# Folding mirrored row chunks while they are made: two image layers on eight cores

## The chip, the cores and the metric

One Trainium2 chip. The program runs on 8 of its cores, each of which computes one image of a batch of 8; nothing is exchanged between them. The metric is the device time of the slowest core in microseconds.

## The reference

Each image has 128 channels and 128 x 128 pixels, in fp32. The kernel computes two layers. Cut to what matters:

```python
# layer 0
e = conv3x3_depthwise(x + polar_fields, conv_w) + conv_b
xf = layernorm_over_channels(e) * ln_g + ln_b
q, k, v = relu(xf @ q_w.T), relu(xf @ k_w.T), xf @ v_w.T     # 8 heads of 16
context = einsum('bhnd,bhne->bhde', k, v)
out = einsum('bhnd,bhde->bhne', q, context) / clip((q * k.sum(-2)).sum(-1), 1e-6)
x1 = out @ proj_w.T + proj_b + x
# layer 1, on x1
q, k, v = W_qkv @ x1                                          # channel attention, 8 heads
out_s = W_proj_s @ (softmax(q @ k.T * scale_s) @ v + conv3x3_depthwise(v, W_dw))
xf = rfft2(x1, norm='ortho')
s = W_ff2 @ gelu(W_ff1 @ x1)
out_f = W_proj_f @ irfft2(xf * rfft2(s, norm='ortho'), norm='ortho')
gate_f, gate_s = sigmoid(W_gsf @ out_s + b_gsf), sigmoid(W_gfs @ out_f + b_gfs)
return x1 + out_s * gate_s + out_f * gate_f
```

## The kernel before

Every engine has a program of its own, written out by hand; semaphores tie them together. A helper `skewed` takes a list of (lag, stage) pairs and, in iteration i, calls each stage for chunk i - lag in the order of the list. So the lists set the order of the work on each engine, and an engine runs its list strictly in that order. A chunk is 4 image rows of 128 pixels (512 columns of 128 channels); there are 32 chunks (`STEPS`). All tiles live in SBUF: two planes of one image each (`plane_a`, which has a frame of zeros round it, and `plane_b`), a ring of slots of one chunk (`ring`, called `ring_r` where it is written rounded), and eight banks of PSUM (`bank`).

First stage (layer 0 up to the context). The depthwise convolution of x is done in pairs of chunks: ScalarE makes a seed from one tap (`make_seed`, L846), VectorE adds seven taps (`add_tap`, L1083, eight rows at a time; the first pair as 14 half taps, `first_taps`, L1098), and TensorE adds the center tap, the polar fields and subtracts the channel mean (`center`, L611 to L614). ScalarE squares and sums (`square_up`, L854, root in L858), VectorE normalizes (`normalize`, L1135), TensorE turns the chunk (`turn_normed`, L623), makes k, q (L632, L639) and adds to the context (L645). ScalarE's relu writes q into `plane_b` (`finish_q`, L876). VectorE takes the first tap of pair n+1 ahead of the last tap of pair n. GpSimd loads the polar fields of a chunk when the one four back is centered (L1341).

Second stage (the rest of layer 0, and the parts of layer 1 that need all of x1). TensorE per iteration: `read_out` (L664, q times context, from `plane_b`), `turn_out` (L673), `project`, `turn_x1` (L690), `make_ff1`, `add_gram` (L706), `make_s` (L716). VectorE: `divide`, `cut_out`, `add_x` (L1174), `cut_gram` (L1202), `save_s` (L1180). ScalarE: `copy_out`, two copies of turned x1 (`copy_x1_t`, L898 and L900), gelu (L906), `round_x1` (L891). SyncE stores x1 and its rounding rest to DRAM and the turned x1 through a transfer into `plane_b` (L528); s goes into `plane_a`. The products that need more than one rounding are split in three (`mm_split`, L575 to L577).

Third stage (Fourier transforms, 32 groups of 4 channels). VectorE folds the upper and lower image half of x1 and of s into sum and difference (`fold`, L1005 and L1006, four operations per group), TensorE transforms the columns (L728, eight products), ScalarE and VectorE sort real and imaginary parts (`split`, `split_up_s`), TensorE transforms the rows (L739), ScalarE copies the spectrum of x1 (`copy_spec`), VectorE multiplies (L1280), GpSimd combines (`pack`), TensorE goes back along the rows (L748, L749), ScalarE writes the group into `plane_b` (L940). A few softmax steps are strewn in between.

Fourth stage. v of layer 1 (`make_v`, split in three), its convolution on VectorE (L1070, seven taps per pair, after a seed by ScalarE), the way back along the columns (`columns_back`, L795, whose weights come by a transfer from `plane_b` into a ring slot, L558), the projections (L812, L813), gates on ScalarE, the last sums on VectorE and GpSimd.

Of the kernel before, what the change touches and what calls it, by code (L numbers as in the profile page):

```python
# [24 lines left out]
ROWS = 4  # L25
# [26 lines left out]
WHOLE = ["q0", "k0", "v0", "q1", "k1", "proj_s", "ff2", "gate_sf"]  # L52
SPLIT = ["gate_fs", "proj0", "ff1", "proj_f", "v1"]
# [108 lines left out]
def conv_seq_kernel(nc, x, w, squares_d, head_of_d, head_cols_d, patches_d, parity_d, out):  # L162
    ctx = ExitStack()
    with ctx:
# [45 lines left out]
        x1_low_d = nc.dram_tensor("x1_low_scratch", (STEPS, 128, CHUNK), F32, kind="Internal").ap()  # L210
# [44 lines left out]

        def gram_parts(t): return 0 + 2 * (t % 2)
        def out_low(t): return 16 + t % 2
# [4 lines left out]
        def x1_t(t): return 26 + t % 2  # L262
        def out_high(t): return 28 + t % 2
        def gelu(t): return 30 + t % 2


        def fold_x(t): return 0 + t % 2
        def fold_s(t): return 2 + t % 2
# [10 lines left out]
        def x1_low_in(t): return (34, 35, 32, 33, 34, 35, 18, 19)[t] if t < 8 else 34 + t % 2  # L279
        def x1_again(t): return 4 + t % 2  # L280
        def y_in(t): return 6 + t % 2
# [15 lines left out]
        def chunk_of(t):  # L297
            q = t // 4
            return (q * 2, q + 16, q * 2 + 1, 31 - q)[t % 4]

        def place_of(t):
            q = t // 4
            return (q * 2, 31 - q, q * 2 + 1, q + 16)[t % 4]


# [77 lines left out]
        x1_t_done = stage("x1_t_done")  # L383
# [4 lines left out]
        s_done = stage("s_done")  # L388
        folded_x = stage("folded_x")
        folded_s = stage("folded_s")  # L390
# [9 lines left out]
        x1_rounded = stage("x1_rounded")  # L400
# [27 lines left out]
        weights_chain = sem("weights_chain")  # L428
        gram_chain = sem("gram_chain")
# [13 lines left out]
        x1_t_saved = [sem(f"x1_t_saved{i}") for i in range(2)]  # L443
        x1_low_stored = [sem(f"x1_low_stored{i}") for i in range(4)]
        x1_loaded = [sem(f"x1_loaded{i}") for i in range(4)]
        x1_low_loaded = [sem(f"x1_low_loaded{i}") for i in range(4)]
        x1_reloaded = [sem(f"x1_reloaded{i}") for i in range(2)]
        y_staged = [sem(f"y_staged{i}") for i in range(2)]
# [12 lines left out]


# [18 lines left out]
        n_setup = 2 + (len(VECTORS) - 1) + 2 + len(WEIGHTS)  # L481

        nat = plane_b[:, H - len(WEIGHTS):H, :]

        @block.sync
        def _(sp):
# [12 lines left out]
            load_rows(slice(0, ROWS + 1), x_first)  # L499
            load_rows(slice(ROWS + 1, PIECE + 1), x_in[0])  # L500
# [4 lines left out]
            for i, name in enumerate(WEIGHTS):  # L505
                sp.dma_start(nat[:, i, :], w[name]).then_inc(loads, 16)
# [64 lines left out]
        def _(pe):  # L571
# [17 lines left out]
            def prepare(t):  # L589

                if t:
                    return
# [828 lines left out]
```

## Time and profile before

| | us |
|---|---|
| median of 3 runs (842.03 to 894.75) | 842.75 |
| the profiled execution | 842.03 |
| its span, slowest core (837.5 to 840.5 over the cores) | 840.5 |
| TensorE busy | 724.3 |
| VectorE busy | 731.8 |
| ScalarE busy | 436.3 |
| GpSimd busy | 350.0 |

The profiled execution's time is 1.5 us above its span, for what lies around the first and the last instruction. Busy time is a sum over the whole span; the engine that sets the pace changes from stage to stage.

### The profile page before, as it was taken

Reading aid. Unit: us, or ns where it says so; the run is one execution under the profiler, and the core shown is the slowest. Engines: PE = TensorE matmul, PEld = TensorE weight load, DVE = VectorE, ACT = ScalarE, POOL = GpSimd, SP = SyncE. Lnnn points to the kernel's source line nnn. Section 1 sums busy time; section 2 is a strip of 40 time slices with the busy share of each in tenths; the row PEclk is TensorE's granted clock in tenths of the full one; section 3 lists DMA queues with packets and bytes.
Section 4 is the critical chain, followed back from the end, with each engine's and each line's share of the span. In section 5 each row is a group of like instructions: output and inputs, shape, how many; then the busy total and the mean of one; then the engine's idle time right before and its main releaser. Section 6 shows DMA issues by size and latency. Waiting matters only on the chain.

```text
span 840.5 us, 15956 instructions; the slowest of 8 cores (837.5 to 840.5 us)
## 1 busy us (share of the span) xinstructions
PE 724.3 (86%) x4479; PEld 592.9 (71%) x4479; DVE 731.8 (87%) x1018; ACT 436.3 (52%) x1000; POOL 350.0 (42%) x288
## 2 busy tenths in 40 slices
PE   0489999999799999987989899999888788788775
PEld 0478988888589999976878788888545445454443
DVE  2989999994388888877999999996999999999995
ACT  1157666676265656643444444444755545456333
POOL 1001110110033223213555555565177877779776
PEclk9989999999899999997999999999999999999999
DMA  7881122220034445453000000002645546545233
GB/s 175 203 207 44 47 51 52 51 52 1 1 144 184 177 163 188 164 189 101 2 1 2 1 1 1 2 1 55 195 152 188 187 134 200 168 153 173 88 114 100
DMA packets 61700, 86.45 MB, mean 103 GB/s; under 512 B 6568, under 2 KB 24624, under 8 KB 61616
## 3 DMA queue, kind: packets, MB, share of 16 engines
q1 hardware_dynamic: 57008, 77.05, 28.5%
q0 software_dynamic: 4608, 8.39, 4.2%
q8 instruction: 40, 0.66, 0.3%
q14 instruction: 44, 0.36, 0.2%
HBM read 43.47 MB, written 25.17 MB: 82 GB/s over the span
## 4 chain that ended last, share of the span: by engine, by line
PE 47%; DVE 35%; issue 14%; DMA 2%; ACT 1%; DVEq 1%; SPq 0%; ACTq 0%
DVE ring L1070 12%; DVE ring L1006 6%; PE bank L612 4%; DVE ring L1280 4%; PE bank L664 4%; DVE ring L1005 4%; PE bank L645 3%; PE bank L632 3%; PE bank L614 3%; PE bank L639 3%; PE bank L716 3%; PE bank L575 3%; PE bank L577 3%; PE bank L576 3%; PE bank L706 2%
## 5 line engine op out<-in xcount | busy, mean ns | idle before, releaser
L1070 DVE SCALAR_TENSOR_TENSOR ring<-plane_a,taps,ring 128x1024 f32<-128x1024 f32 x112 | 201.6, 1810 | 6.1 <-ACT ring L965 2.1
L1083 DVE SCALAR_TENSOR_TENSOR ring<-plane_a,taps,ring 128x1024 f32<-128x1024 f32 x105 | 132.8, 1277 | 5.8 <-PE bank L614 3.9
L1350 POOL TENSOR_TENSOR ring_r<-ring,ring_r 128x512 fp32r<-128x512 f32 x31 | 39.9, 1288 | 141.3 <-ACT ring_r L891 141.3
L575 PE MATMUL bank<-ring_r,weights_high 128*128 128x512 f32 x160 | 87.2, 545 | 12.3 <-DVE ring L1308 9.0
L1341 POOL DMA_DIRECT2D ring_r<-in_patches x32 | 17.1, 536 | 168.0 <-PE bank L614 167.1
L728 PE MATMUL bank<-squares,ring 128*128 128x128 f32 x512 | 70.2, 284 | 13.7 <-DVE ring L1273 10.3
L728 PEld LDWEIGHTS bank<-squares,ring 128*128 128x128 f32 x512 | 63.4, 196 | 18.0 <-issue 17.9
L1383 POOL TENSOR_TENSOR ring<-ring 128x512 f32<-128x512 f32 x31 | 66.6, 2150 | 21.9 <-DVE ring L1308 21.9
L739 PE MATMUL bank<-ring,squares 128*128 128x260 f32 x256 | 67.2, 408 | 8.9 <-DVE ring L1280 8.7
L1362 POOL TENSOR_TENSOR ring<-ring 128x260 f32<-128x260 f32 x32 | 25.5, 798 | 110.0 <-DVE ring L1280 110.0
L1374 POOL TENSOR_TENSOR ring<-ring 128x512 f32<-128x512 f32 x31 | 53.6, 1730 | 37.9 <-ACT ring L982 34.4
L812 PE MATMUL bank<-plane_a,mix 128*128 128x512 f32 x64 | 38.1, 680 | 30.5 <-DVE ring L1070 30.5
L576 PE MATMUL bank<-ring_r,weights_low 128*128 128x512 f32 x160 | 63.8, 399 | 0.0
L577 PE MATMUL bank<-ring_r,weights_high 128*128 128x512 f32 x160 | 63.7, 398 | 0.0
L1377 POOL TENSOR_TENSOR ring<-ring 128x512 f32<-128x512 f32 x31 | 60.6, 1955 | 6.6 <-POOL ring L1374 6.6
L739 PEld LDWEIGHTS bank<-ring,squares 128*128 128x128 f32 x256 | 48.4, 199 | 20.1 <-issue 13.5
L989 ACT ACTIVATE ring<-bank 128x512 f32<-128x512 f32 x32 | 19.1, 598 | 75.5 <-PE bank L813 75.5
L575 PEld LDWEIGHTS bank<-ring_r,weights_high 128*128 128x128 f32 x160 | 31.2, 195 | 37.9 <-issue 36.3
L612 PE MATMUL bank<-ring,plane_a 128*128 128x128 f32 x256 | 57.0, 305 | 0.0
L1280 DVE TENSOR_TENSOR ring<-ring,bank 128x260 f32<-128x260 f32 x128 | 45.8, 420 | 7.6 <-ACT ring L934 5.2
L854 ACT ACTIVATE ring<-bank 128x128 f32<-128x128 f32 x128 | 33.6, 277 | 33.2 <-PE bank L614 33.2
L748 PE MATMUL bank<-squares,ring 128*128 128x128 f32 x256 | 50.1, 278 | 0.3
(161 smaller groups left out, 1953.8 us busy)
## 6 DMA issues: line engine op xcount, KB each, us to landing
ring<-x_scratch SPq DMA_DIRECT2D x64, 256.0 KB, 3.4
ring_r<-in_patches POOLq DMA_DIRECT2D x32, 256.0 KB, 3.0
x_scratch<-ring SPq DMA_DIRECT2D x32, 256.0 KB, 2.0
plane_b<-ring SPq DMA_DIRECT2D x32, 256.0 KB, 2.3
x_low_scratch<-ring_r SPq DMA_DIRECT2D x32, 256.0 KB, 2.4
ring_r<-x_low_scratch SPq DMA_DIRECT2D x32, 256.0 KB, 2.7
ring<-plane_b SPq DMA_DIRECT2D x32, 256.0 KB, 2.5
out<-ring SPq DMA_DIRECT2D x32, 256.0 KB, 3.2
```

What stands on the lines that cost most here:

```text
L575: mm(out, left[0], right[1], start=True, stop=False)
L576: mm(out, left[1], right[0], start=False, stop=False)
L577: return mm(out, left[0], right[0], start=False, stop=True)
L612: mm(o, plane_a[:, t * ROWS + k + PE_TAP // 3, PE_TAP % 3:PE_TAP % 3 + W], ring[:, center_tap, 0:128], start=False, stop=False)
L728: last = mm(bank[:, i, k * 128:(k + 1) * 128], flat(slot)[:, k * 128:(k + 1) * 128], square("col_fwd"), start=True, stop=True)
L739: last = mm(bank[:, 2 + i, 0:4 * KW], square(m), ring[:, slot, 0:4 * KW], start=True, stop=True)
L1070: ins = v.scalar_tensor_tensor(out=eight(slots), in0=tap_rows(t // 2, own[m]), scalar=taps[:, own[m]:own[m] + 1], in1=eight(slots if m els ...
L1083: v.scalar_tensor_tensor(out=eight(parts(n)), in0=tap_rows(n, own[m]), scalar=taps0[:, own[m]:own[m] + 1], in1=eight(parts(n) if m else se ...
L1280: last = v.tensor_tensor(ring[:, prod(t, i), 0:4 * KW], ring[:, spec_x(xs), 0:4 * KW], bank[:, ss, 0:4 * KW], ALU.mult)
L1374: g.tensor_tensor(flat(base(t)), flat(out_s(t)), flat(gate_s(t)), ALU.mult).then_inc(pool_chain, 1)
L1377: g.tensor_tensor(flat(base(t)), flat(base(t)), flat(x1_again(t)), ALU.add).then_inc(base_done, 1)
L1383: g.tensor_tensor(flat(y_out(t)), flat(y_out(t)), flat(base(t)), ALU.add).then_inc(y_done, 1)
```

## The change

- In the second stage the chunks are taken in mirrored pairs, from the middle of the image outwards (`chunk_of`), so that two neighbouring steps hold rows h and 127 - h. When the second of a pair is turned, VectorE adds it to the first straight from PSUM (`pair_x`, `pair_s`) and GpSimd subtracts (`odd_x`, `odd_s`). ScalarE keeps copies for that (`turned_x1`, and a new `keep_s`). The results stand in the planes by channel and then row (`plane_x`, `plane_s`), and `columns` takes its weights from there. The folds of the third stage are gone, and the transfers into `plane_b`.
- q goes to DRAM in the first stage and comes back chunk by chunk (`store_q`, `load_chunk`); x is loaded a second time, since s now lies in `plane_a`.
- turn_x1 waits for VectorE's two readers of bank 4 (`gram_low_done`, `x_pair_read`).
- v of layer 1 is one fp32 product instead of three rounded ones; the rounding rest of x1 is no longer stored and loaded, and `round_x1_in` is gone.
- `columns_back` loads its weights from `plane_x` itself, one channel per element at 512 bytes distance; `stage_y` is gone. VectorE clears the frame of `plane_a` again.
- Start: conv_b and parity are loaded from GpSimd's queue, two of the ten squares first and the others later, the patch products stand behind the first seven half taps, the weights are turned after the second centering and copied by ScalarE (`keep_weights`).
- ScalarE's lags in the first stage are 7, 5 and 7 for scale_shift, square_up and k/q where they were 9, 7 and 9; make_seed keeps 2. The last two k come before the last two q.

```diff
-WHOLE = ["q0", "k0", "v0", "q1", "k1", "proj_s", "ff2", "gate_sf"]
-SPLIT = ["gate_fs", "proj0", "ff1", "proj_f", "v1"]
+WHOLE = ["q0", "k0", "v0", "q1", "k1", "proj_s", "ff2", "gate_sf", "v1"]
+SPLIT = ["gate_fs", "proj0", "ff1", "proj_f"]
...
         def chunk_of(t):
-            q = t // 4
-            return (q * 2, q + 16, q * 2 + 1, 31 - q)[t % 4]
+            return HALF // ROWS + t // 2 if t % 2 else HALF // ROWS - 1 - t // 2
+        plane_x = plane_b[:, :, :].rearrange("p a b -> p (a b)").rearrange("p (c h) -> p c h", h=H)
...
+            def load_chunk(t):
+                done(sp, read_made, t, 4)
+                moved(sp, q_stored, chunk_of(t))
+                sp.dma_start(flat(q_in(t)), q_d[chunk_of(t)]).then_inc(q_loaded[t % 4], 16)
+                done(sp, x1_done, t, 4)
+                sp.dma_start(flat(x_in_b(t)), image_rows(x, chunk_of(t))).then_inc(x_reloaded[t % 4], 16)
...
-            skewed([(4, store_x1), (6, save_x1_t), (6, store_x1_low)])
+            skewed([(0, store_q)])
+            skewed([(4, store_x1), (0, after(4, load_chunk))])
...
             def turn_x1(t):
                 done(pe, x1_done, t)
-                done(pe, gram_high_done, t, 1)
+                done(pe, gram_low_done, t, 1)
+                x_pair_read(pe, t - 1)
...
             def make_v(t):
-                mm_split(bank[:, v_bank(t), :], (high("v1"), low("v1")), (rounded(x1_in(t)), rounded(x1_low_in(t)))
-                         ).then_inc(v_made, 1)
+                mm(bank[:, v_bank(t), :], weight("v1"), flat(x1_in(t)), start=True, stop=True).then_inc(v_made, 1)
...
             def columns_back(t):
-                    last = mm(bank[:, 1, k * 128:(k + 1) * 128], flat(y_in(t))[:, k * 128:(k + 1) * 128],
+                    last = mm(bank[:, 1, k * 128:(k + 1) * 128], plane_x[:, :, t * ROWS + k],
                               square("col_inv"), start=True, stop=True)
...
-            skewed([(9, last_two_at_once(scale_shift)), (7, square_up), (2, make_seed), (9, finish_k), (9, finish_q)])
+            skewed([(7, last_two_at_once(scale_shift)), (5, square_up), (6, keep_weights), (2, make_seed), (7, finish_k),
+                    (7, before(STEPS - 2, finish_q))])
...
             def copy_x1_t(t):
                 done(act, x1_turned, t)
-                done(act, gram_low_done, t, 2)
-                moved(act, x1_t_saved, t, 2)
-                op(flat(x1_t(t)), bank[:, 4, :], ACT.Copy).then_inc(x1_t_done, 1)
                 done(act, gram_added, t, 2)
                 op(rounded(gram_parts(t)), bank[:, 4, :], ACT.Copy).then_inc(gram_high_done, 1)
+                if t < STEPS - 1:
+                    done(act, odd_x_done, t // 2, 2)
+                    op(by_channel(flat(turned_x1(t))), by_row(bank[:, 4, :]), ACT.Copy).then_inc(x1_t_kept, 1)
...
-            skewed([(1, copy_out), (3, copy_x1_t), (4, make_gelu), (2, round_x1)])
+            skewed([(1, copy_out), (3, copy_x1_t), (5, before_last(keep_s)), (4, make_gelu), (2, round_x1)])
...
+            def pair_x(t):
+                if t % 2:
+                    done(dve, gram_high_done, t)
+                    done(dve, x1_t_kept, min(t, STEPS - 2))
+                    held, new = by_channel(flat(turned_x1(t - 1))), by_row(bank[:, 4, :])
+                    v.tensor_tensor(rows_for(plane_x, t, 0), held, new, ALU.add).then_inc(even_x_done, 1)
...
-            skewed([(0, divide), (0, clear_edges), (1, cut_out), (2, add_x), (3, at_end(cut_last_x1)), (4, cut_gram),
-                    (5, save_s), (4, at_end(fold_first_x))])
+            skewed([(0, divide), (1, cut_out), (2, add_x), (3, at_end(cut_last_x1)), (3, pair_x), (3, cut_gram),
+                    (4, at_end(clear_edges)), (5, pair_s)])
...
-            skewed([(0, after(2, fold_up_x)), (0, fold_up_s), (1, split_up_s), (2, multiply), (0, softmax)])
+            skewed([(1, split_up_s), (2, multiply), (0, softmax), (1, at_end(clear_frame))])
```

ScalarE in the first stage, before: from the seed of pair 3 to the seed of pair 4. L846 is the seed (x_in3 is the piece of x that pair 3 reads), L865 scales and shifts a chunk, L854 with L858 squares and roots one (chunks 2 and 3 here), L871 and L876 take k and q.

```order
L846 ACTIVATE ring<-plane_a,taps 128x1024 [waits x_in3,conv0]
L865 ACTIVATE ring<-bank,vectors 128x512 [waits normed]
L854 ACTIVATE ring,sumsq<-bank 128x128 [waits centered,normed_t]
L854 ACTIVATE ring,sumsq<-bank 128x128 x3
L858 ACTIVATE std<-sumsq,eps 128x4 [waits ln_chain]
L871 ACTIVATE ring<-bank 128x512 [waits k_made]
L876 ACTIVATE plane_b<-bank 128x512 [waits q_made]
L865 ACTIVATE ring<-bank,vectors 128x512 [waits normed]
L854 ACTIVATE ring,sumsq<-bank 128x128 [waits centered,normed_t]
L854 ACTIVATE ring,sumsq<-bank 128x128 x3
L858 ACTIVATE std<-sumsq,eps 128x4 [waits ln_chain]
L846 ACTIVATE ring<-plane_a,taps 128x1024 [waits x_in4,conv0]
```

The same place on ScalarE with the change: L881 is the seed, L889 and L893 square and root chunks 2 and 3.

```order
L881 ACTIVATE ring<-plane_a,taps 128x1024 [waits x_in2,conv0]
L900 ACTIVATE ring<-bank,vectors 128x512 [waits normed]
L889 ACTIVATE ring,sumsq<-bank 128x128 [waits centered,normed_t]
L889 ACTIVATE ring,sumsq<-bank 128x128 x3
L893 ACTIVATE std<-sumsq,eps 128x4 [waits ln_chain]
L906 ACTIVATE ring<-bank 128x512 [waits k_made]
L912 ACTIVATE ring<-bank 128x512 [waits q_made]
L900 ACTIVATE ring<-bank,vectors 128x512 [waits normed]
L889 ACTIVATE ring,sumsq<-bank 128x128 [waits centered,normed_t]
L889 ACTIVATE ring,sumsq<-bank 128x128 x3
L893 ACTIVATE std<-sumsq,eps 128x4 [waits ln_chain]
L881 ACTIVATE ring<-plane_a,taps 128x1024 [waits x_in3,conv0]
```

The seed that stands behind the root of chunk 3 belongs to pair 3, where it belonged to pair 4.

VectorE in the middle of the second stage, before: one step and the start of the next (L1158 to L1164 divide, L1195 cut_out, L1174 add_x, L1202 cut_gram, L1180 save_s).

```order
L1202 TENSOR_TENSOR ring_r<-ring,ring_r 128x512
L1180 COPY plane_a<-bank 128x4x128
L1158 TENSOR_SCALAR den<-bank 128x32
L1160 RECIPROCAL rden<-den 128x32
L1164 TENSOR_TENSOR ring<-bank,rden 128x512
L1195 TENSOR_TENSOR ring_r<-bank,ring_r 128x512
L1174 SCALAR_TENSOR_TENSOR ring<-bank,vectors,plane_a 128x512
L1202 TENSOR_TENSOR ring_r<-ring,ring_r 128x512
```

The same engine with the change, in a step with pair additions (L1227 is pair_x, L1253 cut_gram, L1237 pair_s).

```order
L1196 TENSOR_SCALAR den<-bank 128x32
L1198 RECIPROCAL rden<-den 128x32
L1202 TENSOR_TENSOR ring<-bank,rden 128x512
L1245 TENSOR_TENSOR ring_r<-bank,ring_r 128x512
L1213 SCALAR_TENSOR_TENSOR ring<-bank,vectors,ring 128x512
L1227 TENSOR_TENSOR plane_b<-ring,bank 128x128x4
L1253 TENSOR_TENSOR ring_r<-bank,ring_r 128x512
L1237 TENSOR_TENSOR plane_a<-ring,bank 128x128x4
L1196 TENSOR_SCALAR den<-bank 128x32
```

Both additions stand in one step, the first ahead of cut_gram and the second ahead of the next divide; the step after has neither.

## Rows read from the trace of the kernel before

**Rows 1.** Windows by stage: us, busy and instructions of each engine, granted clock, DMA share, GB/s

```profile
34.00:58.00 24.00, 15.50 (x104) 13.71 (x103) 21.18 (x27) 8.67 (x33) 1.58 (x3) 0.79 0.99 249
...
58.00:203.00 145.00, 144.82 (x1128) 128.68 (x1127) 128.85 (x144) 100.39 (x337) 12.69 (x24) 1.00 0.19 46
...
219.50:375.50 156.00, 151.10 (x1089) 138.90 (x1089) 123.68 (x235) 89.17 (x161) 39.93 (x31) 0.98 0.44 163
...
375.50:577.00 201.50, 179.17 (x1207) 162.19 (x1205) 194.67 (x380) 87.93 (x219) 104.22 (x116) 0.97 0.04 12
...
589.00:840.50 251.50, 200.55 (x744) 120.90 (x742) 238.57 (x179) 128.40 (x203) 180.73 (x94) 0.95 0.49 154
```

**Rows 2.** Timeline of the start: start, length, engine, line, operation, idle before and its releaser

```profile
7.55 0.72 ACT L840 ACTIVATE ring<-plane_a,taps 128x512 f32<-128x512 f32 x1 [4.77 <-DMA plane_a<-in_x]
...
18.11 11.69 DVE L1098 SCALAR_TENSOR_TENSOR ring<-plane_a,taps,ring 128x512 f32<-128x512 f32 x14
...
25.16 3.01 PE L586 MATMUL bank<-squares,plane_b 128*128 128x128 f32 x13 [8.17 <-DMA taps<-in_L_conv_W_dw]
```

**Rows 3.** Timeline of GpSimd, its issues of chunk fields, each after a centering

```profile
60.48 0.53 POOL L1341 DMA_DIRECT2D ring_r<-in_patches  x1 [5.72 <-PE bank L614]
...
185.30 0.53 POOL L1341 DMA_DIRECT2D ring_r<-in_patches  x1 [4.79 <-PE bank L614]
```

**Rows 4.** Timeline of two steps in the middle of the first stage

```profile
100.46 1.15 ACT L846 ACTIVATE ring<-plane_a,taps 128x1024 f32<-128x1024 f32 x1 [1.00 <-DVE ring L1083]
...
108.23 0.39 PE L614 MATMUL bank<-squares,ring 128*128 128x128 f32 x2
...
108.72 2.48 DVE L1083 SCALAR_TENSOR_TENSOR ring<-plane_a,taps,ring 128x1024 f32<-128x1024 f32 x2 [0.39 <-PE bank L614]
...
110.00 0.30 ACT L858 ACTIVATE std<-sumsq,eps 128x4 f32<-128x4 f32 x1
...
111.67 0.30 PE L611 MATMUL bank<-ring_r 128*128 128x128 f32 x1
```

**Rows 5.** Timeline of one step in the middle of the second stage

```profile
301.42 1.09 PE L664 MATMUL bank<-read,plane_b 128*128 128x136 f32 x8
...
303.48 0.60 PE L690 MATMUL bank<-squares,ring 128*128 128x128 f32 x4
...
305.36 0.60 ACT L900 ACTIVATE ring_r<-bank 128x512 fp32r<-128x512 f32 x1 [0.41 <-PE bank L706]
...
305.99 1.09 PE L664 MATMUL bank<-read,plane_b 128*128 128x136 f32 x8
...
306.26 0.69 DVE L1180 COPY plane_a<-bank 128x512 f32<-128x512 f32 x1 [0.27 <-PE bank L716]
```

**Rows 6.** A fold while GpSimd is idle (timeline), and the page's group of VectorE's products

```profile
374.27 0.60 DVE L1005 TENSOR_TENSOR ring<-plane_b 128x256 f32<-128x256 f32 x1
...
L1280 DVE TENSOR_TENSOR ring<-ring,bank 128x260 f32<-128x260 f32 x128 | 45.8, 420 | 7.6 <-ACT ring L934 5.2
```

**Rows 7.** Timeline of the third stage: first and 31st row products, and weight loads

```profile
384.67 1.94 PE L739 MATMUL bank<-ring,squares 128*128 128x260 f32 x4
...
441.98 1.61 PEld L739 LDWEIGHTS bank<-ring,squares 128*128 128x128 f32 x8 [0.49 <-issue]
...
443.62 0.41 PEld L748 LDWEIGHTS bank<-squares,ring 128*128 128x128 f32 x2
...
445.51 0.97 PEld L728 LDWEIGHTS bank<-squares,ring 128*128 128x128 f32 x8
...
577.28 1.99 PE L739 MATMUL bank<-ring,squares 128*128 128x260 f32 x8 [0.33 <-DVE ring L1280]
```

**Rows 8.** Timeline of TensorE in the fourth stage, and the page's group of that line

```profile
687.12 2.04 PE L812 MATMUL bank<-plane_a,mix 128*128 128x512 f32 x2 [2.20 <-DVE ring L1070]
...
L812 PE MATMUL bank<-plane_a,mix 128*128 128x512 f32 x64 | 38.1, 680 | 30.5 <-DVE ring L1070 30.5
```

**Rows 9.** The page's DMA issues: count, KB each, median us to landing

```profile
ring<-x_scratch SPq DMA_DIRECT2D x64, 256.0 KB, 3.4
```

More of the change, by code:

```diff
@@ L499, in _ @@
             load_rows(slice(0, ROWS + 1), x_first)
+            sp.dma_start(squares[:, 0:2, :], squares_d[:, 0:2, :]).then_inc(squares_in, 16)
             load_rows(slice(ROWS + 1, PIECE + 1), x_in[0])
-            load_vector("conv_b", patch_set)
-            sp.dma_start(parity[:, :], parity_d).then_inc(patch_set, 16)
-            sp.dma_start(squares[:, :, :], squares_d).then_inc(squares_in, 16)
             load_piece(1)
@@ L506, in _ @@
                 sp.dma_start(nat[:, i, :], w[name]).then_inc(loads, 16)
+            sp.dma_start(squares[:, 2:, :], squares_d[:, 2:, :]).then_inc(loads, 16)
             sp.dma_start(head_of[:, :], head_of_d).then_inc(loads, 16)
@@ L647, in add_context @@
                 last.then_inc(ctx_added, 1)
-            skewed([(2, last_two_at_once(turn_normed)), (0, center), (0, prepare), (3, add_context), (2, make_k), (2, make_q)])
+            skewed([(2, last_two_at_once(turn_normed)), (0, center), (0, turn_weights), (0, prepare), (3, add_context), (2, last_two_at_once(make_k)),
+                    (2, before(STEPS - 2, make_q))])
+            make_q(STEPS - 2)
+            make_q(STEPS - 1)
             pe.wait_ge(small_dve, 1)
@@ L1037, in _, with make_patches @@
-            last.then_inc(patch_chain, 1)
+            def make_patches():
+                dve.wait_ge(squares_in, 16)
+                v.tensor_scalar(ring[:, center_tap, 0:128], square("center"), taps0[:, PE_TAP:PE_TAP + 1], None, ALU.mult)
+                dve.wait_ge(patch_made, 1)
+                v.tensor_copy(ring_r[:, patch_w, 0:128], bank[:, 7, 384:512]).then_inc(patch_chain, 1)
+                dve.wait_ge(patch_chain, 3)
+                for g in (1, 3):
+                    some = slice(g * QUAD, (g + 1) * QUAD)
+                    last = v.tensor_tensor(ring_r[some, patch_w, 0:128], bank[some, 7, 384:512],
+                                           ring_r[some, patch_w, 0:128].bitcast(F32), ALU.subtract)
+                last.then_inc(patch_chain, 1)
@@ L1336, in _ @@
             g = nc.gpsimd
+            i = VECTORS.index("conv_b")
+            g.dma_start(vectors[:, i:i + 1], w["conv_b"].rearrange("(c o) -> c o", o=1)).then_inc(patch_set, 16)
+            g.dma_start(parity[:, :], parity_d).then_inc(patch_set, 16)
             def load_patches(t):
```

274 lines of the change are left out of this document (150 added, 124 removed).

## The prediction

> **What bounds the kernel now.** I read the windows by stage first, then in each stage what the engine with the least idle time does in a step, then the waits that end last there. The windows [rows 1] divide the 840.5 us span: start-up to about 58 us; the first stage, 58 to 203, where TensorE is busy 144.8 of 145 us; the second, 219.5 to 375.5, with TensorE at 151.1 of 156; the third, 375.5 to 577, where VectorE is the fullest (194.7 of 201.5, TensorE 179.2); the fourth, 589 to the end, where VectorE is busy 238.6 of 251.5 and TensorE has 51 us idle. So four sums are wanted, each against the engine that leads there. The profiled execution took 842.0 us for a span of 840.5; the median of the runs is 842.75. I sum against 842.0 and do not correct for the 0.7.
>
> **Start-up: about 9.5 us less.** ScalarE's first seed is ready at 8.3 us, yet the 14 half taps start at 18.1, behind the parity load, the squares and the patch products [rows 2]. The change issues conv_b and parity from GpSimd's queue, loads only two squares early and moves the patch products behind the first seven taps. 7 taps of 0.835 us (11.69 / 14) from 8.4 end at 14.2; the patch products, about 1.2 us, at 15.5; seven more taps at 21.3. Pair 1 then needs its seven long taps of 1.3 and pair 2's first tap, whose seed now stands behind ScalarE's two weight copies. Those wait for all small loads (to 25.2 before) and 3.0 us of transposes, so this seed is ready near 31.3, the pair near 34. I compare at chunk 4: GpSimd's patch issue shows that chunk 4 was centred at 60.5, so it started at 57.9 [rows 3]; now I get center(2) at 34, center(3) near 41 at the lowered clock that row 34 to 58 shows (0.79), its end at 43, and 5.5 for the chain below: 48.5. That is 9.4 less. From 6 (a slow start of the two small loads) to 12.
>
> **First stage: 32 us more, plus 5 for the clock.** The lags of ScalarE's list go from 7 and 9 to 5 and 7, while make_seed stays at 2. The order fences show it: before, the seed of pair 4 (x_in4) follows the squares of chunk 3; now the seed of pair 3 (x_in3) does. VectorE takes the first tap of pair n+1 just ahead of the last tap of pair n, and that last tap releases center(2n). So center(2n) now waits for: centering of chunk 2n-1, its squares and root, the seed, two taps. Before, VectorE's tap waited for the centering alone. Priced by [rows 4]: centering ends at 108.6; the root of its squares runs from 110.0 for 0.30, so a seed could start at 110.25 and end 1.15 later (a seed lasts 1.15, row of 100.46) at 111.4; taps from 111.5, two in 2.48, to 114.0; center at 114.1, where it started at 111.67. That is 2.43 us per pair. The rest of the pair is TensorE's own work, as before, so the period goes from 10.85 ([rows 3]: 185.30 less 60.48, over 23 chunks, is 5.43 each) to 13.3. From center(4) to center(30) there are 13 pairs: 32 us. VectorE (128.9 of 145 us in its window, 9.6 a pair) and ScalarE (7.5) fit in 13.3. TensorE will idle 2.4 us in each pair. Where it idles 2.2 us in a pair today, in the fourth stage, the granted clock is 0.95 instead of 1.00 [rows 1], and after such a wait the row at 687.12 shows a pair of matmuls in 2.04 us, at 1.2 GHz, where all 64 make 38.1 us, 1.19 a pair [rows 8]. 7.8 us of TensorE's work lie in the chain of a pair; at 0.95 that is 0.4 each, 5 us in all. Bounds: 0, and 27 at the 0.79 of the start-up. I take 5, since the waits are alike. The reordered k and q of the last two chunks bring the context 2 us forward, but its transposes then stand behind both q products: nothing.
>
> **Second stage: 2 us more.** TensorE's instructions stay the same, 4.57 us per step (301.42 to 305.99 [rows 5]). VectorE loses the copy of s (0.69) in each step and gets two pair additions in every other step, both in the same one. Nearest rows for one: 0.69 (VectorE's copy of s, 512 elements [rows 5]), and twice 0.60 of a fold alone, which also writes at 512 bytes and has 256 elements [rows 6]. I take 0.82, nearer the first, since the fold's other source is in SBUF too. turn_x1(t) now waits for cut_gram(t-1) where it waited for ScalarE's copy. Counted from read_out's start in [rows 5]: the gram copy starts at +3.94 (305.36), since it waits for add_gram two chunks before; the kept copy follows at +4.42 and ends at +5.02; pair_x +5.2 to +5.95; cut_gram ends at +6.6 to +6.7. turn_x1 is due at 4.57 + 2.06 = +6.63 (303.48 is 2.06 into the step). With the crossing of 0.15 that is 0.15 late in every other step, 16 x 0.15 = 2.4. divide then follows pair_s and ends about +8.9, read_out wants it at 9.14. keep_s costs ScalarE 0.6 of a step in which it worked 2.8 (89.2 / 32), and delays gelu and round_x1 by about a microsecond; both have more than that (gelu of +6.0 is read at +7.0 or later). At 1.2 us per addition it is 0.5 late, 8 us. The load of q: it is issued after x1_done of four chunks before, at 13.6 us after that chunk's read_out, and lands 3.4 later [rows 9], at 17.0, wanted at 18.3. GpSimd, with 1.3 us a chunk now (39.9 / 31), gets two more subtractions per pair of chunks (at 2 us each, 6.6 of 9.1 us) beside VectorE operations that read PSUM. Range here 0 to 10. The last steps no longer wait for plane_b's transfers, 1 us less.
>
> **Third stage: 30 us less.** VectorE has 6.1 us of work per group (194.7 / 32) and drops four folds of it, each 0.60 when alone [rows 6] and longer beside GpSimd: at most 3.7 are left, and it is no longer late. TensorE's stream is next. Its loads run without a gap when nothing waits [rows 7]: rows 441.98 to 443.62, rows_back to 445.51, the columns of x 0.97 and of s 0.97: 5.47 a step, a little less where loads overlap; I take 5.40. Now it is 577.28 less 384.67 [rows 7], over 30 steps, 6.42. ScalarE has 2.7 a group (87.9 / 32), GpSimd 3.6 (104.2 / 29). The loop rows, copy_spec, multiply, rows takes 2.0 (row 577.28), two of ScalarE's copies under 1.0 and VectorE's four products 1.4 (45.8 / 32), with the crossings under 5. 30 x (6.42 - 5.40) = 30.6, of which I keep 30, as softmax's few matmuls stay. Bounds 25 to 33.
>
> **Fourth stage: nothing.** VectorE's 7 taps per pair and two gate operations are unchanged, GpSimd's three too. ScalarE loses a 0.62 us rounding per step, SyncE two transfers: neither is waited for. Plain fp32 v, one product in two passes in place of three rounded ones, moves TensorE by a few tenths of a microsecond per chunk either way, into 1.6 us of idle per step (51 / 32). The open price is the 512 byte stride of columns_back's weight loads, eight of 0.12 per step (0.97 / 8 [rows 7]); no row has a strided load. The nearest row is a fold alone, 0.60 for 256 elements, where VectorE's multiply has 0.42 for 260 [rows 6]: 1.4 times as long. That would be 0.4 us a step, hidden in the idle 1.6. By the Trainium skill ("SBUF — State Buffer", Door 1: The DMA port swizzle), each access that crosses to a new 16-byte line pays a penalty, and fp32 can stride only within 4 elements; it speaks against this edit, and the fold's row agrees in direction.
>
> **The sum.** 842.0 - 9.5 + 32 + 5 + 2 - 1 - 30 + 0 = 840.5; I call it 840. That is within 2% of before, which is about what a measurement of this kernel tells from no change.
>
> **Rivals.** First, that the seed's new place costs nothing (its wait is already over, or VectorE has another reason to be later): then the first stage keeps 10.85 per pair and the time is 840 - 37 = 803. For it: VectorE's tap waits for centering only 0.39 us today. Against it: the two order pieces, and that ScalarE is strictly in order. 0.10. Second, slower: TensorE's clock. It decides if each 2.4 us gap in the first stage is followed by a spell at 1.2 GHz that covers a centering; for: 687.12. At the start-up's 0.79 the chain is 27 instead of 5 us longer, 862. 0.10. Third, the second stage turns from TensorE to VectorE or to q's load: it decides when an addition costs over 1.2 us or q lands over 4.7 us after its issue; at 2 us per addition VectorE has 10.6 per pair against 9.14, 16 x 1.5 = 24 more, 862; half of that is as likely, 851. 0.12. Fourth, slower than before: strided loads. TensorE overtakes VectorE when a step's eight loads cost 1.6 us more than their 0.97, that is 2.6 times as long; at four times, 2.9 more, the stage grows by 32 x 1.3 = 42, 882. The fold's 1.4 speaks against. 0.07.
>
> **How the numbers follow.** The forecast itself has 0.61, and its own range from the bounds of its terms is 828 to 852. To hold eight in ten I go from 823, which leaves out the first rival, to 864, which takes in the second and third. Faster by over 2% (under 826): the first rival and a little of the forecast's low end, 0.14. Slower by over 2% (over 859.6): half of the second, a third of the third, most of the fourth and a tail, 0.18. The rest, 0.68, is within 2%.
>
> **What would show it.** In the profile after: GpSimd's patch issues 26.5 us apart over four chunks, and VectorE's tap waiting some 2.5 us for ScalarE's seed once per pair; center(4) near 48; TensorE in the second stage at 4.6 to 4.7 a step; the third with a step of 5.3 to 5.5 and TensorE over 95% busy; the fourth as long as now, with the strided weight loads below 0.3 us. A patch issue every 5.4 us would prove the first-stage step wrong, TensorE's clock under 0.9 there my price of it.

## The result and the profile after

The changed kernel takes 857.9 us (median of 4 runs, 856.6 to 861.4) against 842.5 before: a ratio of 1.019, with a 95% interval of 1.015 to 1.023. It is slower by 1.9%, where the forecast of 840 was a shade faster than before. In some executions the cores of one die run at a lower clock from end to end; the ratios and times here leave such executions out, and the readings of traces leave out such cores. The profiled execution took 857.6 us for a span of 855.9, on core 5, the slowest; cores 0, 3 and 4 ended near 845, the others at 851 to 856. That spread of 10 us is part of the answer.

The windows of the changed kernel on core 5, cut at its own stages. Columns: window, length, busy time and instructions of PE, PEld, DVE, ACT and POOL, granted clock of TensorE, DMA share, GB/s:

```profile
34.00:58.00 24.00, 19.35 (x114) 17.83 (x115) 15.06 (x19) 9.09 (x35) 1.58 (x3) 0.79 0.99 253
58.00:122.00 64.00, 50.10 (x311) 44.93 (x310) 39.48 (x48) 28.44 (x91) 3.70 (x7) 0.83 0.21 65
122.00:246.00 124.00, 101.81 (x786) 90.65 (x786) 88.02 (x98) 67.47 (x232) 8.45 (x16) 0.99 0.25 73
263.40:405.00 141.60, 136.14 (x965) 123.30 (x966) 106.95 (x204) 87.32 (x167) 67.08 (x53) 0.96 0.51 158
425.00:594.00 169.00, 164.34 (x1229) 156.21 (x1228) 99.29 (x263) 86.56 (x217) 81.83 (x118) 1.00 0.02 8
606.00:855.90 249.90, 220.78 (x714) 141.03 (x712) 235.10 (x179) 116.41 (x175) 174.97 (x94) 0.97 0.30 94
```

Against [rows 1]: in the first stage TensorE, which had been busy all the time, now idles a fifth of it, and for the first 64 us also at a clock of 0.83. The third stage has shrunk: from the last read-out to VectorE's first tap of the fourth stage (588.9 us before, 605.9 after) it takes 200.6 us instead of 231.8, with TensorE 97% busy. The fourth is as it was.

The milestone that splits the loss from the gain is the first read-out, the start of the second stage, at 219.5 before [rows 1]. The kernel before on core 1, then the changed kernel on core 5 and on core 0 (first and last start at the end of the numbers):

```profile
L664 PE MATMUL bank<-read,plane_b x256: 277/279/567, 219.5 to 357.1; 128*128 128x136 f32 x128
...
L690 PE MATMUL bank<-read,ring x256: 279/279/567, 263.4 to 405.3; 128*128 128x136 f32 x128
...
L690 PE MATMUL bank<-read,ring x256: 278/279/567, 251.3 to 392.0; 128*128 128x136 f32 x128
```

So on the slowest core 43.9 us are lost up to there, where I had forecast 27.5; from there to the end it takes 592.5 us instead of 621.0, 28.5 less, where I had forecast 29.

**The steady first stage.** GpSimd's issue after every centering of an even chunk in the changed kernel, and the chain between two of them (timeline: start, length, engine, line, operation, idle before and its releaser):

```profile
145.21 0.30 ACT L893 ACTIVATE std<-sumsq,eps 128x4 f32<-128x4 f32 x1
145.42 1.14 ACT L881 ACTIVATE ring<-plane_a,taps 128x1024 f32<-128x1024 f32 x1
...
146.72 2.48 DVE L1119 SCALAR_TENSOR_TENSOR ring<-plane_a,taps,ring 128x1024 f32<-128x1024 f32 x2 [3.18 <-ACT ring L881]
...
149.67 0.30 PE L631 MATMUL bank<-ring_r 128*128 128x128 f32 x1 [2.76 <-DVE ring L1119]
...
152.68 0.53 POOL L1395 DMA_DIRECT2D ring_r<-in_patches  x1 [7.79 <-PE bank L634]
...
154.97 0.31 PE L631 MATMUL bank<-ring_r 128*128 128x128 f32 x1
...
158.84 0.30 ACT L893 ACTIVATE std<-sumsq,eps 128x4 f32<-128x4 f32 x1
159.05 1.14 ACT L881 ACTIVATE ring<-plane_a,taps 128x1024 f32<-128x1024 f32 x1
...
166.31 0.53 POOL L1395 DMA_DIRECT2D ring_r<-in_patches  x1 [7.79 <-PE bank L634]
```

This is the chain of [rows 4] with the seed inside it. The root at 145.21 is that of the odd chunk; the seed starts 0.21 later, two taps follow it, and the next even centering starts at 149.67 after 2.76 us of idle TensorE. From there to the seed at 159.05 it goes through the odd centering (154.97) and its squares. The period is 159.05 - 145.42 = 13.63 us, and 166.31 - 152.68 gives the same. I had 13.3, from 10.85 before [rows 3].

**The place I did not see.** Not all of the 43.9 us is that chain. Two stretches of VectorE and TensorE of the changed kernel around chunk 6:

```profile
61.61 0.53 POOL L1395 DMA_DIRECT2D ring_r<-in_patches  x1 [5.03 <-PE bank L634]
...
62.12 0.16 DVE L1090 COPY scale_col<-bank 128x1 f32<-128x1 f32 x1 [7.88 <-PE bank L617]
...
66.70 0.63 PE L643 MATMUL bank<-squares,ring 128*128 128x128 f32 x4 [2.04 <-DVE ring L1173]
70.50 0.45 PE L631 MATMUL bank<-ring_r 128*128 128x128 f32 x1 [3.17 <-DVE ring L1119]
70.74 0.73 PE L632 MATMUL bank<-ring,plane_a 128*128 128x128 f32 x2
...
75.65 0.53 POOL L1395 DMA_DIRECT2D ring_r<-in_patches  x1 [13.51 <-PE bank L634]
```

VectorE reaches its second weight step (moved from chunk 2 to 6) and waits 7.9 us for small products that TensorE makes only after centering(5). Behind that wait, in VectorE's queue, stand the taps of chunks 6 and 7, so TensorE then idles 2.04 and 3.17 us, and the centering that follows runs at the lower of TensorE's two clocks (1.2 instead of 2.4 GHz): its first product lasts 0.45 where the rows above have 0.30. The same windows as above, for core 5 and then for core 0, show a granted clock of one half there on both; on core 0 it is full again from 72 us on.

```profile
70.00:75.00 5.00, 4.50 (x21) 4.53 (x22) 4.37 (x6) 0.00 (x0) 0.00 (x0) 0.50 0.00 0
...
66.00:72.00 6.00, 5.21 (x25) 5.24 (x26) 4.67 (x6) 0.45 (x4) 0.06 (x1) 0.52 0.00 0
72.00:122.00 50.00, 40.65 (x313) 35.56 (x311) 34.08 (x38) 28.68 (x98) 4.17 (x8) 1.00 0.28 80
```

**The third stage**, on TensorE of the changed kernel, two of its row products:

```profile
454.89 1.92 PE L776 MATMUL bank<-ring,squares 128*128 128x260 f32 x8
...
508.60 1.92 PE L776 MATMUL bank<-ring,squares 128*128 128x260 f32 x8
```

They are ten steps apart, 5.37 us each (6.42 before, from [rows 7]); I had 5.40. The page's groups for the strided loads of columns_back, and for VectorE's wait for the seed:

```profile
L1119 DVE SCALAR_TENSOR_TENSOR ring<-plane_a,taps,ring 128x1024 f32<-128x1024 f32 x105 | 132.8, 1277 | 42.7 <-ACT ring L881 40.5
...
L830 PEld LDWEIGHTS bank<-squares,plane_b 128*128 128x128 f32 x256 | 59.9, 310 | 19.5 <-issue 17.8
L590 PE MATMUL bank<-ring_r,weights_high 128*128 128x512 f32 x128 | 66.7, 521 | 3.1 <-DVE ring L1358 1.7
```

### The profile page after: what moved, and what is told of

Its sections match the earlier page's. It is cut to its first block, busy times and chain, and to the rows that moved or that the text cites. A ratio compares the mean times of both kernels' runs of the same rounds, so it can differ in the third digit from the quotient of the medians.

```text
span 855.9 us, 15774 instructions; the slowest of 8 cores (845.0 to 855.9 us)
## 1 busy us (share of the span) xinstructions
PE 746.0 (87%) x4447; PEld 618.7 (72%) x4447; DVE 627.2 (73%) x893; ACT 433.1 (51%) x1000; POOL 359.4 (42%) x320
## 4 chain that ended last, share of the span: by engine, by line
PE 59%; DVE 20%; issue 13%; ACT 5%; DMA 2%; DVEq 1%; ACTq 0%; SPq 0%; POOL 0%; POOLq 0%
DVE ring L1106 13%; PE bank L776 7%; PE bank L632 4%; PE bank L634 4%; PE bank L690 4%; PE bank L765 3%; PE bank L786 3%; PE bank L785 3%; PE bank L757 3%; DVE ring L1119 3%; PE bank L743 3%; PE bank L667 2%; PE bank L654 2%; PE bank L590 2%; PE bank L661 2%
## 5 line engine op out<-in xcount | busy, mean ns | idle before, releaser
L1119 DVE SCALAR_TENSOR_TENSOR ring<-plane_a,taps,ring 128x1024 f32<-128x1024 f32 x105 | 132.8, 1277 | 42.7 <-ACT ring L881 40.5
L889 ACT ACTIVATE ring<-bank 128x128 f32<-128x128 f32 x128 | 33.8, 278 | 103.1 <-PE bank L634 103.1
L631 PE MATMUL bank<-ring_r 128*128 128x128 f32 x128 | 43.0, 336 | 48.5 <-DVE ring L1119 40.3
L830 PEld LDWEIGHTS bank<-squares,plane_b 128*128 128x128 f32 x256 | 59.9, 310 | 19.5 <-issue 17.8
L1454 POOL TENSOR_TENSOR ring<-ring 128x512 f32<-128x512 f32 x31 | 66.9, 2160 | 16.5 <-DVE ring L1358 16.5
L590 PE MATMUL bank<-ring_r,weights_high 128*128 128x512 f32 x128 | 66.7, 521 | 3.1 <-DVE ring L1358 1.7
L1445 POOL TENSOR_TENSOR ring<-ring 128x512 f32<-128x512 f32 x31 | 47.7, 1537 | 47.5 <-ACT ring L1029 46.6
L631 PEld LDWEIGHTS bank<-ring_r 128*128 128x128 f32 x128 | 28.1, 219 | 51.9 <-issue 51.9
L632 PE MATMUL bank<-ring,plane_a 128*128 128x128 f32 x256 | 64.0, 337 | 0.0
L1448 POOL TENSOR_TENSOR ring<-ring 128x512 f32<-128x512 f32 x31 | 60.8, 1962 | 6.6 <-POOL ring L1445 6.6
L776 PE MATMUL bank<-ring,squares 128*128 128x260 f32 x256 | 61.6, 383 | 1.1 <-DVE ring L1322 1.1
L830 PE MATMUL bank<-squares,plane_b 128*128 128x128 f32 x256 | 60.6, 380 | 1.1 <-DVE ring_r L1364 1.0
L634 PE MATMUL bank<-squares,ring 128*128 128x128 f32 x256 | 56.4, 307 | 0.0
L592 PE MATMUL bank<-ring_r,weights_high 128*128 128x512 f32 x128 | 50.9, 398 | 0.0
L591 PE MATMUL bank<-ring_r,weights_low 128*128 128x512 f32 x128 | 50.8, 397 | 0.0
```

The lines of the kernel that those rows point to most:

```text
L590: mm(out, left[0], right[1], start=True, stop=False)
L591: mm(out, left[1], right[0], start=False, stop=False)
L592: return mm(out, left[0], right[0], start=False, stop=True)
L631: mm(o, rounded(patch(t))[:, k * 128:(k + 1) * 128], ring_r[:, patch_w, 0:128], start=True, stop=False)
L632: mm(o, plane_a[:, t * ROWS + k + PE_TAP // 3, PE_TAP % 3:PE_TAP % 3 + W], ring[:, center_tap, 0:128], start=False, stop=False)
L634: last = mm(o, flat(part(t))[:, k * 128:(k + 1) * 128], square("center"), start=False, stop=True)
```

## The experiments

**The seed, alone, in either kernel.** The first run puts the seed of the changed kernel back to where it stood among the squares; the second does nothing but give the kernel before the new lags.

```diff
 # the changed kernel, ScalarE's list of the first stage
-(6, keep_weights), (2, make_seed), (7, finish_k), ...
+(6, keep_weights), (0, make_seed), (7, finish_k), ...
```

> The changed kernel with one number changed: ScalarE makes the seed of a pair in the step of the pair's first chunk instead of two steps later, which puts it behind the squares of the chunk five steps back, as in the kernel before. Theory A (the seed's place sets the period of the first stage: 13.63 us a pair after, 10.85 before): 13 pairs give back 2.8 us each, 36 us, and the early pairs some of theirs, so 814 to 822 us. Theory B (the early pairs are long, 15 to 19.6 us, because TensorE had the low clock and waited there for other things; the seed explains only the steady pairs): 822 to 830. Theory C (the seed's place costs nothing, the stage is long for the later start and the q stores): 853 to 860.

Measured: 815.9 us, a single execution, 42 less than the changed kernel and 27 less than the kernel before.

```diff
 # the kernel before
-skewed([(9, last_two_at_once(scale_shift)), (7, square_up), (2, make_seed), (9, finish_k), (9, finish_q)])
+skewed([(7, last_two_at_once(scale_shift)), (5, square_up), (2, make_seed), (7, finish_k), (7, finish_q)])
```

> The kernel before with only the four lags of ScalarE's list of the first stage changed to those of the changed kernel (squares 5 behind instead of 7, the rest 7 instead of 9). Nothing else of the change is in it. Theory A: the period of the first stage grows from 10.85 to 13.6 us a pair, 15 pairs of it in this kernel's even start, so 842.5 + 35 to 45 = 877 to 887 us. Theory C: 842 to 846.

Measured: ratio to before 1.054 (1.052 to 1.056), 887 us. GpSimd's issues after two even centerings, on core 5:

```profile
117.98 0.53 POOL L1341 DMA_DIRECT2D ring_r<-in_patches  x1 [7.77 <-PE bank L614]
...
131.60 0.53 POOL L1341 DMA_DIRECT2D ring_r<-in_patches  x1 [7.78 <-PE bank L614]
```

13.62 us: the changed kernel's period, in a kernel that has nothing else of the change. Theory A stands in both directions, and theory C (my first rival) falls: the q stores have no part in it. Its first read-out, on the same core:

```profile
L664 PE MATMUL bank<-read,plane_b x256: 277/279/567, 255.9 to 393.9; 128*128 128x136 f32 x128
```

**How late may the seed be?** With the two edits that follow below and the seed early, one number was stepped.

```diff
-(6, keep_weights), (0, make_seed), (7, finish_k), ...
+(6, keep_weights), (1, make_seed), (7, finish_k), ...
```

> The kernel with q loaded early, the weight step late and the seed in the step of its first chunk, with one number changed: the seed one step later than that (two steps is the changed kernel, none is the kernel before). The seed then waits for the squares of one more chunk, the even one. In the trace of the changed kernel the path from the end of an odd centering to the next even one is squares, seed and two taps, 5.8 us, with TensorE idle 2.8 us of it. With the seed already behind the even chunk's squares, it is made while TensorE still has 5.3 us of the odd chunk ahead of it, so TensorE should not wait: 805 us, as without the step, within 2. If one step already makes a chain: some 17 to 40 us more, 822 to 845.

Measured: 803.9 us, ratio to before 0.955 (0.954 to 0.957); with lag 0 it is 805.2, the same. TensorE does not wait once between 58 and 200 us; this is the window from 58 to 122 on core 1:

```profile
58.00:122.00 64.00, 64.00 (x499) 56.77 (x498) 59.04 (x70) 43.78 (x146) 6.07 (x12) 1.00 0.34 99
```

Two chunks late, with the same weight step but without the earlier load of q, the kernel takes 856 us and more (the next run). So the cost is a step, not a slope: one chunk late is free, two chunks late close a loop through both centerings. Behind the even chunk's squares the seed is made while TensorE still has an odd chunk's work ahead; behind the odd chunk's squares nothing is left to cover it.

**The wait at chunk 6.** VectorE's second weight step moved two chunks later, first in the changed kernel, then together with the early seed.

```diff
 def take_weights(t):
     ...
-    if t == 6:
+    if t == 8:
         dve.wait_ge(pe_ready, 2)
```

> The changed kernel with VectorE's second weight step (it waited there 7.9 us for TensorE's small products) moved from the step of chunk 6 to that of chunk 8. If the stall is on the path: 858 - 8 = 850 us. If the seed's chain is late there anyway and takes the time back: 855 to 858.

Measured: ratio to before 1.022 (1.012 to 1.031), against the changed kernel's 1.019. As a time it decides nothing. Its trace does: core 5's first read-out and window,

```profile
L690 PE MATMUL bank<-read,ring x256: 278/279/564, 244.8 to 385.8; 128*128 128x136 f32 x128
...
58.00:122.00 64.00, 50.65 (x392) 44.62 (x392) 47.88 (x58) 34.43 (x115) 4.76 (x9) 1.00 0.27 76
```

TensorE is busy for as long as in the changed kernel (50.65 of 64 us against 50.10), but at a clock of 1.00 it gets 392 instructions through instead of 311, and the read-out starts 18.6 us earlier, 4.6 of which it was ahead at centering(3) already. Cores 2 and 3 do the same (244.6 and 246.3). Core 4 has no stall either and still had a clock of 0.95 (read-out at 251.3); cores 0, 1, 6 and 7 had 0.76 to 0.78 in this window and are not compared here. In the fastest execution of this kernel, 855.6 us, the cores ended between 837 and 854. As long as some core loses clock, the slowest core's time barely moves.

> Both of the edits before on the changed kernel: the seed in the step of its first chunk and the second weight step at chunk 8. Theory A with the stall on the path beside it: 806 to 815 us, some 5 to 8 under the seed's edit alone. If the seed's edit has already removed the stall or hides it: the same as the seed's edit alone within 1 us. Theory C: 850 to 858.

Measured: 808.0 us, ratio 0.959 (0.957 to 0.961), 8 less than the early seed alone. The read-out of core 5:

```profile
L690 PE MATMUL bank<-read,ring x256: 277/279/563, 211.1 to 351.8; 128*128 128x136 f32 x128
```

Where nothing else keeps TensorE waiting, the stall is worth 8 us, together with the low clock behind it (from 58 to 122 us, 0.92 to 0.95 on the cores of the early seed alone, 1.00 here).

**The clock, with the waits left in.** Idle products fill TensorE's gaps.

```diff
 def center(t):
+    if t % 2 == 0 and t >= 4:
+        done(pe, normed_t, t, 2)
+        for _ in range(14 if t == 6 else 10):
+            mm(bank[:, t % 2, 0:128], spread[:, :], square("center"), start=True, stop=True)
     if t:
         pair_done(pe, conv0, t)
```

> The changed kernel with idle work for TensorE: before the centering of every even chunk from 4 on, ten 128x128 products (14 at chunk 6) that nothing reads, into the bank that the centering then overwrites. They fill the gap in which TensorE waits 2.8 us for VectorE's last tap, and change no wait. Theory D (beside the seed's chain, the lowered clock costs the first stage some 9 to 11 us on the cores that show 0.81 to 0.84 between 58 and 122 us, core 5 among them; cores at 0.95 there end at 845): the clock stays near 1.0, all cores end near 843 to 846, so 845 to 850 us against 858. Theory E (the clock is a symptom: the pairs are long through the wait of VectorE at chunk 6 and the chain alone): 856 to 862, the filler adds what exceeds the gap.

Measured: 850.6 us, ratio 1.011 (1.009 to 1.013), with all eight cores ending at 842 to 848 and 0.97 to 1.00 in that window on each. Core 5:

```profile
58.00:122.00 64.00, 59.39 (x465) 54.47 (x464) 47.74 (x53) 31.10 (x102) 4.23 (x8) 0.97 0.24 71
```

No wait was removed and work was added, yet 7 us came back: theory D stands, at the edge of its range, and E falls. The granted clock is a cost of its own here, and it hits some cores and not others.

> The filler of the run before, together with VectorE's second weight step at chunk 8 instead of 6; the seed stays two steps late. What is left of the loss in the first stage is the seed's chain alone: 13 to 14 periods of 2.8 us more than before, less some 9 us of an earlier start, less some 27 us of the stages behind: 842.5 + 36 to 39 - 9 - 27 = 842 to 845 us. If the clock has no part of its own: as the run with the weight step moved alone, 850 to 856.

Measured: 849.3 us, ratio 1.009 (1.006 to 1.011). I expected 842 to 845. The seed's chain, with a filled TensorE and no stall, still costs 41 us against the 808.0 of the early seed; the idle products overrun their gaps and are 1.7 us of it (204.7 us from GpSimd's issue after centering(3) to the first read-out, 203.0 on core 5 of the late weight step alone, without them). Core 5 did start its read-out at 245.1, but cores 2 and 4 at 251, with the clock at 1.00: on those the first centering ended some 4 to 5 us later than on core 5 (issue at 23.4 and 23.2 against 18.7), and the delay stays.

**The strided loads.** The inverse transform reads other elements of the plane than it should, 128 neighbours, and so leaves out the right result.

```diff
-last = mm(bank[:, 1, k * 128:(k + 1) * 128], plane_x[:, :, t * ROWS + k], ...
+last = mm(bank[:, 1, k * 128:(k + 1) * 128], plane_x[:, t * ROWS + k, :], ...
```

> The kernel with the seed and the weight step moved, and the loads of the inverse columns in the fourth stage taken from 128 neighbouring elements of the plane instead of elements 512 bytes apart; the inverse transform then has wrong operands (this part of the computation is changed, the work is not). If the stride is what makes a load 310 ns: loads back to 190 ns. If these loads are hidden behind VectorE: 805 to 809 us, no change to the 807 with the stride. If they are on the path: 128 chunk parts x 0.24 us = up to 30 us less, 777 us.

Measured: 806.6 us, ratio 0.957 (0.955 to 0.960): no difference to 0.959. The group of these loads in the fourth stage, in this run and then in the run with the stride:

```profile
L830 PEld LDWEIGHTS bank<-squares,plane_b 128*128 128x128 f32 x242 | 31.2, 194 | 21.0 <-issue 21.0
```

```profile
L830 PEld LDWEIGHTS bank<-squares,plane_b 128*128 128x128 f32 x250 | 58.5, 310 | 19.2 <-issue 17.4
```

The stride makes each load 1.6 times as long, and all of it is hidden behind VectorE.

**The load of q in the second stage.**

```diff
-skewed([(4, store_x1), (0, after(4, load_chunk))])             # q and x behind the store
+skewed([(0, after(4, load_chunk)), (4, store_x1), (0, after(4, load_x))])   # q ahead, x behind
```

> The kernel with the seed and the weight step moved, and on SyncE's queue the load of q issued ahead of the store of x1 instead of behind it, some two steps earlier; everything else stays. The second stage is 141.7 us against 137.5 before, and its read-out waits 2.6 us for q loads. If the waits for q are the difference: 803 to 805 us. If it is the rest (ScalarE's and VectorE's pair work in TensorE's way): 806 to 808, no change.

Measured: 805.2 us, ratio 0.957 (0.955 to 0.960), not to be told from 0.959. The read-outs' waits for q, 1.5 to 3.3 us a core, are gone on seven cores and 0.8 on the eighth, and no more than that could have come back.

**The start-up.**

```diff
-skewed([..., (0, center), (0, turn_weights), (0, prepare), ...      # turn_weights at t == 1
+skewed([..., (0, turn_weights), (0, center), (0, prepare), ...      # turn_weights at t == 0
```

> The kernel with q loaded early, the weight step late and the seed early, and TensorE's transposes of the weights put back ahead of the first centering, where they wait for all weights and vectors to land. Nothing else of the start-up is undone. In the trace of this kernel the first centering ends at about 19 us, against 32 before. If the place of the transposes is what the earlier start rests on: the later centering of chunk 4 slips by about 9 us and so does the end, 805 + 8 to 10 = 813 to 815 us. If VectorE's taps are late there anyway and take it back: 805 to 808.

Measured: 806.8 us, ratio 0.959 (0.957 to 0.960), 1.6 above the run without this edit, and 2.8 above the one with the seed one step late. My expectation was 8 to 10. The first centering does slip, on core 5 from 15.4 to 23.9 us, but chunk 4's issue there only moves from 48.3 to 50.0: VectorE's long taps of pair 1 are the later ones there. The place of the transposes is at most 2 or 3 us of what the start-up gained; the rest I put down to the earlier taps, which no run takes apart.

## Why the prediction was right or wrong

The forecast of 840 lies 18 us below the result, and the step that failed is the first stage with its clock term. Up to the first read-out I had -9.5 + 32 + 5 = 27.5 us, and core 5 lost 43.9. VectorE's stall at chunk 6 stood in the sum at nothing, without a reason; the clock was put at 5 us by a mechanism that the runs don't show; and the seed's chain was 4 us too small. The pieces can be read apart from the centering of chunk 3 on, the last one before the late seed is felt. GpSimd's issue behind it, in the kernel before (core 1), the kernel before with the new lags (core 5), the early seed without the stall (core 5), the late seed without the stall (core 5), and the changed kernel on core 0 and core 5:

```profile
54.24 0.53 POOL L1341 DMA_DIRECT2D ring_r<-in_patches  x1 [3.89 <-PE bank L614]
...
53.53 0.53 POOL L1341 DMA_DIRECT2D ring_r<-in_patches  x1 [4.17 <-PE bank L614]
...
45.32 0.53 POOL L1395 DMA_DIRECT2D ring_r<-in_patches  x1 [4.09 <-PE bank L634]
...
41.78 0.53 POOL L1395 DMA_DIRECT2D ring_r<-in_patches  x1 [4.56 <-PE bank L634]
...
42.73 0.53 POOL L1395 DMA_DIRECT2D ring_r<-in_patches  x1 [3.89 <-PE bank L634]
...
46.35 0.53 POOL L1395 DMA_DIRECT2D ring_r<-in_patches  x1 [4.79 <-PE bank L634]
```

| | issue, chunk 3 | first read-out | between | step |
|---|---|---|---|---|
| before | 54.2 | 219.5 | 165.3 | |
| early seed, no stall | 45.3 | 211.1 | 165.8 | +0.5 |
| before with the new lags, no stall | 53.5 | 255.9 | 202.4 | chain, +37.1 to before |
| late seed, no stall, clock 1.00 | 41.8 | 244.8 | 203.0 | chain, +37.2 to the early seed |
| changed kernel, core 0, clock 0.95 | 42.7 | 251.3 | 208.6 | stall and the clock behind it, +5.6 |
| changed kernel, core 5, clock 0.83 | 46.4 | 263.4 | 217.0 | more lowered clock, +8.5 |

- **Start-up, -9.5 forecast, -7.9 measured on core 5.** At chunk 3 the forecast had about 11 us less than before. Core 5 is the latest of the changed kernel there; the others have their issue at 41.6 to 43.8, where before had 52.1 to 54.9. Part of its working was off: I had the taps start at 8.4 us, and they start at 11.2, as VectorE waits for the parity load until 10.9; and the transposes are worth 2 or 3.
- **The seed's chain, +32 forecast (33 counted from chunk 3), +37.2 measured.** The mechanism is right: the place in the order, the two taps behind it, the odd squares ahead of it; the size is 4 us short. The period is 13.63, not 13.3, as the centering starts 0.47 us after the end of the two taps (146.72 + 2.48 to 149.67), where I allowed 0.1.
- **VectorE's stall at chunk 6: not forecast, +5.6 with the low clock behind it.** The diff moves a weight step of VectorE and the products that it waits for, and the prediction names neither. It misses the wait that this puts in VectorE's queue, with the taps behind it. Following the products would have found it: they stand after centering(5), which ends at 61 us, and VectorE waits for them from 54 on. With TensorE's gaps filled and the clock at 1.00 the stall costs only 2.5 us: the issues after centering(5) and centering(6) are 11.9 us apart, against 9.4 with the gaps filled and no stall. In the changed kernel they are 14.0 apart, against 8.3 in the late weight step's run.
- **The clock, +5 forecast, +8.5 measured on core 5, besides its part in the stall.** I spread 0.4 us over each of the 13 pairs, for a gap in each. That is not what came. From chunk 12 on core 5 runs its period of 13.6 us with the same gaps, and the late weight step's cores 2, 3 and 5 have them throughout at a clock of 1.00. Cores 0, 3 and 4 do show the 0.95 of the forecast from 58 to 122 us, but on core 0 it is one spell behind the stall, so the match is luck; the other five show 0.81 to 0.84. My second rival wanted such a spell behind every gap, at 22 us, and that did not come either. The filler run shows that it is the clock and not the waits: 7 us back with every wait in place.
- **Second stage, +2 forecast, +4 measured.** From the first read-out to the last it takes 141.9 us on core 5; before, 137.6 on the profiled core and up to 139.4 on others. Waits for q are 2.6 of it on this core. With those waits all but gone, in the run with q loaded early, the stage still takes 139.4 to 141.1 us over the cores; what the rest is, no run here takes apart. The third rival did not come: VectorE has 35 us of idle time there.
- **Third stage, -30 forecast and 1 more for the transfers, -31.2 measured.** A step of 5.37 against my 5.40; TensorE, at 97%, is what stops it there.
- **Fourth stage, 0 forecast, -1.6 measured.** The strided loads cost 310 ns against 195 before. I took 1.4 times from the fold and said it would stay hidden; it is 1.6 and it does. The fourth rival is out.

Where core 5 loses its 8.5 us can be read from later issues. Chunk 4's is here for core 0 of the changed kernel (56.05 on core 5):

```profile
52.58 0.53 POOL L1395 DMA_DIRECT2D ring_r<-in_patches  x1 [9.33 <-PE bank L634]
```

The issues of chunk 12 are at 113.4 on core 0, 125.4 on core 5, and 121.0 on core 1, which had been a microsecond ahead of core 0 at chunk 4: so the lowered clock takes 8.5 us on either, all of it between chunks 6 and 12, behind the stall. A late start is a matter of its own. What a core is late at chunk 4 it stays late, in a chain or without one: before, the cores lie 2.0 us apart there (58.5 to 60.5) and 2.1 at the first read-out (217.5 to 219.6).

The stall is not needed for such a loss. Without it core 4 of the late weight step took 209.2 us from chunk 3 to the read-out, where cores 2, 3 and 5 took 203, and cores 3, 6 and 7 of the kernel before with the new lags took 208 to 210, where cores 2, 4 and 5 took 202.4.

From the first read-out to the end the second, third and fourth stage make 4.3 - 31.2 - 1.6 = -28.5. With 842.0 and the 43.9 that is 857.4, for 857.6 in the profiled execution; as all of it is read on the same two cores, the sum has to close and proves no single term.

The end-to-end price of the seed, 42 to 45 us, is larger than its 37 in the chain: where TensorE is made to wait, some cores also lose clock. The change without its seed's lag and its stall takes 804 to 808 us; all of what was lost in the first stage lay in two lines that the fold of the mirrored pairs doesn't need.

What stays open: why five cores of the eight lost the clock again after the stall and three did not, in one and the same run. All eight have the same instructions and the same stall; their first centerings end up to 4.4 us apart, and the lost cores are neither the early nor the late ones.

## What to carry to other kernels

When lags of a skewed list are changed, write down for each operation that is left in place what it now stands behind, and follow the loop once round: late work is free until the loop closes, and from there whatever the loop is longer than the old period is paid in every period. For each small step that is moved, look at both queues, and at whether the product that it waits for itself waits for the waiting engine. And where a new gap appears on TensorE, price the clock by the worst core that the trace shows at such gaps, not by the mean one.

## What the runs showed of the hardware

A weight load of 128 x 128 fp32 whose elements lie 512 bytes apart takes 310 ns where a contiguous one takes 194. The Trainium skill ("SBUF — State Buffer", Door 1: The DMA port swizzle) has it that consecutive accesses within one 16-byte line run at full speed and each new line is penalised; the direction agrees, and the size here is 1.6 times.

TensorE was made faster here by giving it more to do: with idle products in gaps of 2.8 us the granted clock of the same 64 us went from 0.81 to 0.84 on five cores and 0.95 on three to 0.97 or 1.00 on all eight, and the kernel gained 7 us. The same gaps, left empty, cost one core nothing (203.0 us from chunk 3 to the read-out, clock 1.00) and another core of the same run 6 us (209.2, clock 0.95 from 58 to 200 us).
